# Clipping up + 1 on GpSimd, one chunk ahead of the weighing, in place of VectorE

**Profiler page.** One profiled execution on the slowest core, in us unless ns is written; L12 is line 12 of the kernel. 1 busy time (PEld: TensorE's weight loads), 2 busy tenths in 40 slices (PEclk: granted clock), 3 DMA queues, 4 the chain that ended last, 5 costly groups with the idle time before them and its releaser, 6 DMA issues.

```text
span 666.4 us, 10160 instructions
## 1 busy us (share of the span) xinstructions
PE 610.5 (92%) x3596; PEld 350.2 (53%) x3596; DVE 497.8 (75%) x1050; ACT 460.0 (69%) x717; POOL 214.9 (32%) x177
## 2 busy tenths in 40 slices
PE   4779999899999999899998999989998999989996
PEld 2545556555565555555565555645555455655453
DVE  3896876878688876978868786788768887687742
ACT  4666677766687676866777767776777767777642
POOL 5352322433233421434224332333305341143200
PEclk9998999999999999999999999999999999999958
DMA  6780006100240005200061002510052000610000
GB/s 195 230 277 0 3 2 221 49 1 2 82 166 23 4 1 200 70 0 3 1 222 48 2 2 61 178 31 3 1 177 78 1 3 2 222 31 2 1 1 17
DMA packets 29490, 43.62 MB, mean 65 GB/s; under 512 B 2568, under 2 KB 20032, under 8 KB 27264
## 3 DMA queue, kind: packets, MB, share of 16 engines
q1 hardware_dynamic: 29440, 42.97, 19.6%
HBM read 27.87 MB, written 2.25 MB: 45 GB/s over the span
## 4 chain that ended last, share of the span: by engine, by line
PE 71%; ACT 16%; SPq 3%; issue 3%; DVE 3%; DMA 2%; ACTq 0%; DVEq 0%
PE y L412 19%; PE scores L444 8%; PE values_misc L456 8%; ACT s_buf L657 6%; ACT values_misc L626 6%; PE gate L354 4%; PE up L354 4%; PE gate L356 4%; PE values_misc L428 4%; PE gate L355 3%; PE values_misc L468 3%; PE up L356 2%; PE up L355 2%; ACT scores L626 2%; ACT u_buf L663 2%
## 5 line engine op out<-in xcount | busy, mean ns | idle before, releaser
L1073 POOL TENSOR_TENSOR aw_buf<-s_buf,comb_all 128x512 f32<-128x512 f32 x128 | 166.9, 1304 | 300.7 <-DVE s_buf L883 190.1
L897 DVE TENSOR_TENSOR probs<-scores,bias 128x384 f32<-128x384 f32 x256 | 133.8, 550 | 48.0 <-PE scores L445 45.5
L412 PE MATMUL y<-aw_buf,dn_t 128*128 128x512 f32 x256 | 143.9, 644 | 0.0
L657 ACT ACTIVATE s_buf<-gate,gate_bias 128x512 f32<-128x512 f32 x128 | 88.0, 687 | 80.3 <-PE gate L356 79.5
L681 ACT ACTIVATE probs<-probs 128x768 f32<-128x768 f32 x128 | 106.0, 846 | 48.5 <-DVE probs L897 47.2
L883 DVE SCALAR_TENSOR_TENSOR s_buf<-s_buf,u_buf 128x512 f32<-128x512 f32 x128 | 106.1, 829 | 2.5
L663 ACT ACTIVATE u_buf<-up,up_bias 128x512 f32<-128x512 f32 x128 | 87.9, 687 | 15.1 <-PE up L356 13.4
L354 PE MATMUL gate<-xn_hi,gu_lo 128*128 128x512 f32 x128 | 78.8, 615 | 6.4 <-ACT s_buf L657 6.4
L878 DVE TENSOR_SCALAR u_buf<-u_buf 128x512 f32<-128x512 f32 x128 | 72.3, 565 | 16.2 <-ACT u_buf L663 16.2
L444 PEld LDWEIGHTS scores<-q_rows,k_rows 32*128 32x128 f32 x256 | 33.8, 188 | 68.1 <-issue 39.7
L888 DVE TENSOR_REDUCE row_max<-scores 128x2 f32<-128x512 f32 x64 | 44.2, 691 | 33.6 <-PE scores L428 33.6
(11 more groups left out here) (111 smaller groups left out, 820.8 us busy)
## 6 DMA issues: line engine op xcount, KB each, us to landing
comb_all<-comb_dram SPq DMA_DIRECT2D x16, 1024.0 KB, 6.8
q_rows<-qk_hi SPq DMA_DIRECT2D x16, 256.0 KB, 4.5
k_rows<-qk_hi SPq DMA_DIRECT2D x16, 256.0 KB, 4.6
x_in<-in_x SPq DMA_DIRECT2D x8, 256.0 KB, 3.3
probs<-in_gu_t SPq DMA_DIRECT2D x8, 256.0 KB, 4.0
bias<-dist_dram SPq DMA_DIRECT2D x4, 512.0 KB, 8.3
q_rows<-qk_lo SPq DMA_DIRECT2D x8, 256.0 KB, 4.5
k_rows<-qk_lo SPq DMA_DIRECT2D x8, 256.0 KB, 4.3
```

Of the source, the lines that this page charges most:

```text
L412: nc.tensor.matmul(Y.ps[:], dn_t[:, k, :], aw_buf[:, k % AW_SLOTS, :], start=False, stop=False).then_inc(slot_free, 1)
L657: nc.scalar.activation(s_buf[:, k % SU_SLOTS, :], GATE.ps[:], ACT.Silu, bias=gate_bias[:, col:col + 1], scale=ALPHA).then_inc(GATE.free, 1)
L897: nc.vector.tensor_tensor(probs[:, u % P_SLOTS, :], s.ps[:, 0:384], bias[:, h, :], ALU.add).then_inc(s.free, 1)
L1073: nc.gpsimd.tensor_tensor(aw_buf[:, k % AW_SLOTS, :], s_buf[:, k % SU_SLOTS, :], comb_all[:, k // 2, :], ALU.mult).then_inc(weighted, 1)
```

**Old kernel.**

| | before |
|---|---|
| median time | 662.73 us (2 runs, 658.38 to 667.08) |
| profiled execution: time, span | 668.43 us, 666.4 us |
| PE busy | 610.5 us (92%) |
| DVE (VectorE) busy | 497.8 us (75%) |
| ACT (ScalarE) busy | 460.0 us (69%) |
| POOL (GpSimd) busy | 214.9 us (32%) |

**Task.**

```python
xn = _layernorm(x)
x = x + attn(xn) + ffn(xn)        # attn: 16 heads of 8, causal, with a relative-position bias

# ffn: 8 experts of 256, the top 4 of a router weighted by a softmax
gate_up = jnp.einsum('nd,ejd->nej', x, gate_up_proj) + gate_up_proj_bias
gate, up = jnp.split(gate_up, 2, axis=-1)
gate = jnp.minimum(gate, SWIGLU_LIMIT)
up = jnp.clip(up, -SWIGLU_LIMIT, SWIGLU_LIMIT)
act = (up + 1.0) * gate * jax.nn.sigmoid(SWIGLU_ALPHA * gate)
out = jnp.einsum('nei,edi->ned', act, down_proj) + down_proj_bias
y = jnp.einsum('ned,ne->nd', out, combine.astype(out.dtype))
```

**Patch.** The clip leaves VectorE's program and enters GpSimd's, with the same operation and limits. GpSimd clips chunk k + 1 before it weighs chunk k, and VectorE's product of a chunk waits on a new semaphore `clipped`.

```diff
             def activate(k):
                 s, u = s_buf[:, k % SU_SLOTS, :], u_buf[:, k % SU_SLOTS, :]
-                needs("clipped")
+                dve.wait_ge(GATE.free, pr.skip(GATE))
+                pr.skip(UP)
+                dve.wait_ge(clipped, clipped_n.step())
                 nc.vector.scalar_tensor_tensor(s, s, CLIP, u, ALU.min, ALU.mult).then_inc(act_ready, 1)
...
                     for j in pairs[:1]:
                         reduce_max(*j)
-                    clip_up(k - 1)
                     for j in pairs[1:]:
                         reduce_max(*j)
                     activate(k - 1)
...
+            def clip_up(k):
+                pr.skip(GATE)
+                pool.wait_ge(UP.free, pr.skip(UP))
+                u = u_buf[:, k % SU_SLOTS, :]
+                nc.gpsimd.tensor_scalar(u, u, LIMIT + 1.0, 1.0 - LIMIT, ALU.min, ALU.max).then_inc(clipped, 1)
+
+            def clip_and_weigh(first, last):
+
+                for k in range(first, last):
+                    if k + 1 < CHUNKS:
+                        clip_up(k + 1)
+                    weigh(k)
...
             def body(t, last):
-                for k in range(AHEAD - 1, CHUNKS):
-                    weigh(k)
+                clip_and_weigh(AHEAD - 1, CHUNKS)
...
                     pr.skip(M0, 6)
-                    for k in range(AHEAD - 1):
-                        weigh(k)
+                    clip_up(0)
+                    clip_and_weigh(0, AHEAD - 1)
```

More of the change, by code:

```diff
@@ L185, in build_layer @@
         probs_ready = sem("probs_ready")
-        act_ready, weighted = sem("act_ready"), sem("weighted")
+        act_ready, weighted, clipped = sem("act_ready"), sem("weighted"), sem("clipped")
         slot_free = sem("slot_free")
@@ L780, in _ @@
             own = pr.count(dve_step)
+            clipped_n = pr.count(clipped)
             pv_n, scored_n = pr.count(PV.full), [pr.count(x) for x in scored]
@@ L953, in _ @@
             for k in range(2):
-                clip_up(k)
                 activate(k)
@@ L971, in body @@
                     activate(k - 1)
-                clip_up(CHUNKS - 1)
                 activate(CHUNKS - 1)
@@ L1023, in body @@
                 if not last:
-                    clip_up(0)
                     activate(0)
@@ L1032, in body @@
                         normalise()
-                    clip_up(3)
                     activate(3)
@@ L1036, in body @@
                 if not last:
-                    clip_up(4)
                     activate(4)
@@ L1087, in _ @@
             inverse_std()
-            for k in range(AHEAD - 1):
-                weigh(k)
+            clip_up(0)
+            clip_and_weigh(0, AHEAD - 1)
             pr.skip(M0)
-            pr.skip(GATE, AHEAD)
-            pr.skip(UP, AHEAD)
             def body(t, last):
-                for k in range(AHEAD - 1, CHUNKS):
-                    weigh(k)
-                pr.skip(GATE, CHUNKS - AHEAD)
-                pr.skip(UP, CHUNKS - AHEAD)
+                clip_and_weigh(AHEAD - 1, CHUNKS)
                 if not last:
```

**Effect.** The edit hardly moved the run time (+0.49%).

| | before | after |
|---|---|---|
| median time | 665.62 us (42 runs, 658.27 to 670.84) | 667.99 us (43 runs, 661.95 to 673.21) |
| ratio to before | | 1.0049, 95% interval 1.0027 to 1.0071 |
| profiled execution, span | 666.4 us | 668.9 us |
| VectorE busy | 497.8 us | 465.2 us |
| GpSimd busy | 214.9 us | 310.9 us |

The change costs about half a per cent, some 3.3 us (0.0049 x 665.6). The medians of the table take in every run and lie 2.4 us apart, while the ratio and its interval leave out the slow runs, those over 1.5% above the fastest of their kernel, of which the profiled run of before (668.43 us) is just one.

What follows compares the result with a forecast made beforehand. The prediction took TensorE, busy for 92% of the span, to bound the kernel. About 0 from VectorE's saving and about +1 us at the tile boundaries gave 664 us, between 655 and 676.

Steps and rivals of the forecast that it cites:

- TensorE sets the time: Whole kernel: TensorE is busy for 92% of the span and is 71% of the chain that ended last.
- The saving: VectorE, per tile: up to 5 us saved behind a busy TensorE gives about 0 in time.
- shortens no wait on the chain: VectorE, only 3% of the chain that ended last: removing its clips shortens no wait there, about 0 gained.
- The cost of a product that waits for a clip on another engine: At each tile's boundary: product waits for GpSimd's clip, 0.1 to 0.2 us a tile, about +1 us in all.
- the four slots and the nine chunks to the down product: Chunk waits: four slots of s and u, and a weighing used nine chunks later, mostly cover the waits between engines.
- The clip's price: On GpSimd: a clip takes an estimated 0.95 us, so about 122 us are added there.
- The strongest way to the other side: Round the boundary: product and GpSimd's work in series, 3.1 us a chunk; slower by over 2%: 0.11.

**Why the prediction was nearly right on the time and wrong on the place.**

**The main cause.** The change made the kernel 0.49% slower (0.27% to 0.71%), because at the end of each tile's score stage the clip of chunk 15 stands in GpSimd's order between the weighings of chunks 13 and 14 (its products with the router's weight). Counted from the last negated row maximum, with which that stage ends, the weighing of chunk 14 so starts 0.4 us later, and VectorE's last product, in front of the additions of the bias that open the probabilities, ends only 0.55 us after that weighing. It is stretched by the weighing in both kernels, 1.64 us before and 1.79 us after, where it takes 0.69 us alone. The first addition comes 2.34 us after that maximum instead of 2.05, 0.29 us in each of 8 tiles. That is 2.3 of the 2.5 us between the two profiled spans, and 0.34% of the time, within the interval. With the clip of chunk 15 alone put back on VectorE that stretch was 1.74 us and the kernel took 0.9963 of the time before; with all clips on GpSimd and the weighing of chunk 14 held back until the last product was done it was 1.67 us and the time 0.9958.

**The time: in the range, but the size in part by luck.** The prediction gave 664 us, between 655 and 676, with 0.85 for a change within 2%; 667.99 us came. The 664 is some 1 us above 662.73 us, the median of two runs of before, and 42 runs put that median at 665.62, so nearly 3 of the 4 us between 664 and 668 are the starting figure. The 1 us itself was allowed for a place where nothing was lost, and that the loss found elsewhere is of a like size is luck.

**TensorE sets the time, so the relief of VectorE buys little: right for most of the tile.** From VectorE's copy of v, at the boundary between two tiles, to the last negated maximum, in which 15 of the 16 chunks are clipped, tiles 1 to 6 took 47.2 to 47.5 us before and after, each the same to 0.1 us. With the clips of chunks 0 to 7 back on VectorE they took the same again. The saving was put at up to 5 us of VectorE per tile; the clips were 9.0 us per tile (72.3 / 8), and VectorE's busy time fell by 4.1 (32.6 / 8).

**What VectorE saves "shortens no wait on the chain": wrong at one place.** VectorE is on the path where the last products meet the first additions. With 15 clips on GpSimd and only the last on VectorE, this stretch was 0.31 us a tile shorter than in the kernel before. The traces show how: the products of chunks 13 and 14 then run back to back, and the two weighings behind them without a gap, in place of a product, a clip and a product that take turns with the weighings. The prediction took VectorE's 3% of the chain for nothing that a shorter VectorE could change, and left out the end of the score stage, where the kernel before already had a product stretched to 1.64 us.

**The cost of a product that waits for a clip on another engine, allowed as 0.1 to 0.2 us a tile at the tile's boundary, +1 us: the wrong place and too small.** The boundary cost nothing in tiles 1 to 6. There GpSimd's clip and weighing take 2.37 us a chunk against ScalarE's 2.82 us from gate to gate; that the four slots and the nine chunks to the down product cover the rest, as the prediction had it, fits this but was not tried by itself. The term belongs to the end of the stage, 0.29 us a tile, where VectorE has to finish the last chunk before it can start on the additions.

**The clip's price, estimated at 0.95 us: too high.** Alone it took 0.61 us on GpSimd, the same as the copy of that shape; beside VectorE's product some 0.94; on average 0.741 us, 94.8 us in all against the 122 forecast. Nothing hung on it at the boundary.

**The strongest way to the other side, VectorE's product and GpSimd's work in series: the mechanism was right, the sum was not.** The prediction named this as what could make the kernel slower by over 2%, at 3.1 us a chunk. The products round the boundary stretched to 1.4 to 1.8 us. But a chunk did not cost 3.1 us: clip and weighing kept their pace of 2.37 us, and it was the product that waited, inside that pace. The price appeared only where a stretched product had something on the path behind it.

The Trainium skill's page "SBUF — State Buffer", section "Who interferes with whom", says that a VectorE instruction with two SBUF inputs contends with a GpSimd instruction that reads SBUF, that the pair of ports they share is an exclusive lock, and that the order of issue decides who blocks. The trace agrees: the weighing that began 0.03 us ahead of the last product took 1.26 us, no longer than elsewhere, and the product ended 0.56 us after it.

**What to carry to other kernels.**

Work that is moved to an idle engine enters that engine's fixed order, so look at what it is put in front of at the end of each stage: there one chunk of the 16 cost 0.60 us a tile while the other 15 gave back 0.31. Where two engines hold each other up, the order of their starts decides which of them pays, and one wait that lets the instruction on the path go first was worth 0.67 us a tile. A chain of waits that runs through a full engine is no proof of a cost; compare the length of the same stretch, mark to mark, in both traces.

**What the runs showed of the hardware.**

Beside a weighing on GpSimd, VectorE's product hardly moved: begun 0.03 us after it in the changed kernel, and 0.29 us after it in the kernel before, it ended 0.55 us after the weighing in both, in every tile, and alone it takes 0.69 us. With the order reversed the weighing paid: begun at 227.95, while the second of two products in a row ran to 228.47, it took 1.65 us instead of some 1.27.

The last tile's attention took 38.86 us in the profiled run of before and 31.10 us in that with the clip of chunk 15 back, with the same work on TensorE (225 and 226 records of matmuls). The windows view of the last tile (window, us, then the busy time of each engine, and PEclk, the granted clock), first of before:

```profile
573.34:620.57 47.23, 43.60 (x199) 26.23 (x200) 37.32 (x68) 35.20 (x54) 18.25 (x14) 1.00 0.18 61
...
622.63:661.49 38.86, 36.99 (x225) 18.29 (x224) 18.15 (x41) 18.16 (x27) 1.27 (x1) 0.69 0.01 1
```

and of the kernel with the clip of chunk 15 back on VectorE:

```profile
570.49:618.97 48.48, 45.15 (x199) 26.92 (x200) 34.28 (x54) 35.33 (x55) 29.67 (x30) 0.96 0.16 57
...
620.71:651.81 31.10, 28.43 (x226) 14.45 (x224) 18.17 (x41) 18.07 (x28) 1.27 (x1) 1.00 0.01 2
```

The granted clock was 0.69 there in the one, a mean of time at 2.4 and at 1.2 GHz, and 1.00 in the other, after stretches in which TensorE was busy for 92% and 93%. That is 7.8 us, more than twice what the change moves: of the 9.7 us between these two spans the stretch ahead of the additions explains 8 x 0.31 = 2.5. The changed kernel had 0.69 there as well (38.85 us), so between the profiled runs of before and after the last tile's clock is no part of the loss. Among single runs it can be: of the runs with a mean granted clock of 0.988 or more, 14 of each kernel with 0.992 on average, the medians are 661.3 us before (runs beside the experiments) and 663.2 us after, 1.9 us apart and not 3.3. What decides in which runs it falls was not tried.
